# Expert layers of a 16-sequence hybrid network: tiles that gather their rows by token number

## The edit

Normalised rows are kept in SBUF (`xn`) and stored once, in token order, to a DRAM table `tokens`. The normalising and scoring stage becomes one unrolled pass: the statistics of 16 tiles at a time, half of the scaling on ScalarE, two PSUM banks for the transposes. Behind the slots, an inverse table (slot to token) is made: two one-hot tables for each of the 64 picks (tile of 75, lane of 128), the first weighted by the token number on ScalarE, and 64 matmuls that sum into one PSUM bank. The scatter stage is gone. In the loop, GpSimd gathers each slot tile's rows from `tokens` by the table's column, in place of SP's plain load. The zero fill of the old table at the start of the program is gone too.

```diff
-                def body(g, u):                                    # the scatter stage, on GpSimd
-                    for t in range(G):
-                        pool.wait_ge(staged.sem, staged.at(g, t + 2))
...
-                        for r in range(2):
-                            pool.indirect_dma_start(
-                                slots_in.rearrange("t p d -> (t p) d"),
-                                bass.IndirectOffsetOnAxis(slot_now[:, u, t, r:r + 1], 0),
-                                rows_in[:, u, t, :], None).then_inc(scattered.sems[u], 16)
...
+                    for half in range(2):                          # normalising, VectorE
+                        for t in range(half * HALF, (half + 1) * HALF):
+                            dve.bn_stats(stats[:, t, :], x[:, t, :]).then_inc(stat_done, 1)
+                        for t in range(half * HALF, (half + 1) * HALF):
+                            dve.wait_ge(stat_done, t + 1)
+                            dve.bn_aggr(mv[:, t, :], stats[:, t, :]).then_inc(mv_done, 1)
+                    for t in range(0, TILES, 2):
+                        dve.wait_ge(powered, 5 + 4 * (t // HALF))
+                        dve.tensor_scalar(xn[:, t, :], x[:, t, :], mv[:, t, 0:1], rstd[:, t:t + 1],
+                                          ALU.subtract, ALU.mult).then_inc(scaled_v, 1)
...
+                    for c in range(CHUNKS):                        # the same, TensorE
+                        pe.wait_ge(scaled_v, (c + 1) * CT // 2)
+                        pe.wait_ge(scaled_s, (c + 1) * CT // 2)
...
+                        for t in range(CT):
+                            last = pe.transpose(turn_bank[c % 2][:, t * P:(t + 1) * P], xn[:, c * CT + t, :], ident[:])
+                        last.then_inc(tr_done, 1)
+                        if c > 0:
+                            scores(c - 1)
...
+                    for c in range(CHUNKS):                        # one-hot tables, VectorE
+                        u = c % 2
+                        if c > 1:
+                            dve.wait_ge(mapped, c - 1)
+                        for hot, of, at, count in ((hot_tile, tile_at, tile_f, M0.TABLE_TILES),
+                                                   (hot_lane, lane, lane_f, P)):
+                            dve.tensor_tensor(hot[:, u, :, :], of[:].unsqueeze(1).to_broadcast([P, PICKS, count]),
...
+                                              ALU.is_equal).then_inc(hot_done, 1)
...
+                    for c in range(CHUNKS):                        # the inverse table, TensorE
+                        pe.wait_ge(hot_done, 2 * c + 2)
+                        pe.wait_ge(weighted, (c + 1) * CT)
+                        for n in range(PICKS):
+                            last = pe.matmul(ps_n[:, 0:M0.TABLE_TILES], hot_lane[:, c % 2, n, :],
+                                             hot_tile[:, c % 2, n, :], start=(c == 0 and n == 0),
+                                             stop=(c == CHUNKS - 1 and n == PICKS - 1))
+                        last.then_inc(mapped, 1)
...
+                for j in range(SLOT_TILES + 2):                    # the loop's rows, GpSimd
+                    pool.wait_ge(row_tr.sem, row_tr.at(j - 2, 1))
+                    pool.sem_inc(turns, 1)
+                    pool.indirect_dma_start(row[:, j % 2, :], None, tokens.rearrange("t p d -> (t p) d"),
+                                            bass.IndirectOffsetOnAxis(source[:, j:j + 1], 0)
+                                            ).then_inc(loaded.sems[j % 2], 16)
...
-                def load(j, u):                                    # the loop's rows before, SP
-                    sp.wait_ge(row_tr.sem, row_tr.at(j - 2, 1))
-                    sp.dma_start(row[:, u, :], slots_in[j]).then_inc(loaded.sems[u], 16)
```

More of the change, by code:

```diff
@@ L345, in feed_forward @@
         ctx.clear(nc)
[L348 to L354, removed]
 def early(group):
@@ L370, with routed_experts @@
     TABLE_TILES = SLOT_TILES + 3
[L371 to L383, removed]
+def routed_experts(nc, name, x, ident, w1, w3, w2, gate_w, consts, tokens, slots_out, slot, share, loaded):
+    E, EH, EB, SLOT_TILES = M0.E, M0.EH, M0.EB, M0.SLOT_TILES
+    order, upper, ones, tile_at, lane, token_at = consts
     with Phase() as ctx:
@@ L395, in signal @@
             return Signal(sem(n), per)
-        ps_g = ps("ps_g", [P, CT, E])
+        ps_g = ps("ps_g", [P, TILES, E])
         ps_a = [ps(f"ps_a{i}", [P, EH]) for i in range(2)]
@@ L400, in routed_experts @@
         ps_n = ps("ps_n", [P, CW])
-        norm = Norm(nc, ctx, name, x, ident, CT, ps=ps_n)
         score = sb("score", [P, TILES, E])
-        moments = sb("moments", [P, TILES + CT, 2])
-        rstds = sb("rstds", [P, TILES + CT])
         expert = sb("expert", [P, M0.TABLE_TILES], I32)
[L409 to L466, removed]
@@ new lines, in routed_experts, with tmp, _, evict @@
+        source = sb("source", [P, M0.TABLE_TILES], U32)
+        xn = sb("xn", [P, TILES, D])
+        turns, token_stored = sem("turns"), sem("token_stored")
+        stat_done, mv_done, powered = sem("stat_done"), sem("mv_done"), sem("powered")
+        scaled_v, scaled_s = sem("scaled_v"), sem("scaled_s")
+        tr_done, xT_done, score_mm = sem("tr_done"), sem("xT_done"), sem("score_mm")
+        with ExitStack() as local:
+            def tmp(n, shape):
+                return local.enter_context(nc.sbuf_tensor(f"{name}_{n}", shape, F32))
+            stats = tmp("stats", [P, TILES, 6])
+            mv = tmp("mean_var", [P, TILES, 2])
+            veps, less, rstd, shift, power = (tmp(n, [P, TILES]) for n in ("veps", "less", "rstd", "shift", "power"))
+            xT = tmp("xT", [P, 2, CW])
+            turn_bank = (ps_n, ps_b[1])
+            HALF = TILES // 2
+            with nc.Block() as block:
+                @block.vector
+                def _(dve):
+                    for half in range(2):
[8 more added lines that the diff above has]
+                                          ALU.subtract, ALU.mult).then_inc(scaled_v, 1)
+                    dve.wait_ge(score_mm, CHUNKS)
+                    dve.tensor_copy(score[:], ps_g[:])
+                @block.gpsimd
+                def _(pool):
+                    pool.memset(power[:], -0.5).then_inc(powered, 1)
+                    for half in range(2):
+                        at = slice(half * HALF, (half + 1) * HALF)
+                        pool.wait_ge(mv_done, (half + 1) * HALF)
+                        pool.tensor_scalar(veps[:, at], mv[:, at, 1], LN_EPS, None, ALU.add).then_inc(powered, 1)
+                        pool.tensor_scalar(less[:, at], mv[:, at, 0], -1.0, None, ALU.mult).then_inc(powered, 1)
+                        pool.wait_ge(powered, 3 + 4 * half)
+                        pool.tensor_tensor(rstd[:, at], veps[:, at], power[:, at], ALU.pow).then_inc(powered, 1)
+                        pool.wait_ge(powered, 4 + 4 * half)
+                        pool.tensor_tensor(shift[:, at], less[:, at], rstd[:, at], ALU.mult).then_inc(powered, 1)
+                @block.scalar
+                def _(act):
+                    def evict(c):
+                        act.wait_ge(tr_done, c + 1)
+                        if c > 1:
+                            act.wait_ge(score_mm, c - 1)
+                        act.activation(xT[:, c % 2, :], turn_bank[c % 2][:], ACT.Copy).then_inc(xT_done, 1)
+                    for c in range(CHUNKS):
+                        for t in range(c * CT + 1, (c + 1) * CT, 2):
+                            act.wait_ge(powered, 5 + 4 * (t // HALF))
+                            act.activation(xn[:, t, :], x[:, t, :], ACT.Identity, bias=shift[:, t:t + 1],
+                                           scale=rstd[:, t:t + 1]).then_inc(scaled_s, 1)
+                        if c > 0:
+                            evict(c - 1)
+                    evict(CHUNKS - 1)
+                @block.tensor
+                def _(pe):
+                    def scores(c):
+                        pe.wait_ge(xT_done, c + 1)
+                        for t in range(CT):
+                            last = pe.matmul(ps_g[:, c * CT + t, :], xT[:, c % 2, t * P:(t + 1) * P], gate_w[:],
+                                             start=True, stop=True)
+                        last.then_inc(score_mm, 1)
+                    for c in range(CHUNKS):
+                        pe.wait_ge(scaled_v, (c + 1) * CT // 2)
+                        pe.wait_ge(scaled_s, (c + 1) * CT // 2)
+                        if c > 1:
+                            pe.wait_ge(xT_done, c - 1)
+                        for t in range(CT):
+                            last = pe.transpose(turn_bank[c % 2][:, t * P:(t + 1) * P], xn[:, c * CT + t, :], ident[:])
+                        last.then_inc(tr_done, 1)
+                        if c > 0:
+                            scores(c - 1)
+                    scores(CHUNKS - 1)
+                @block.sync
```

(86 more changed lines are left out.)

## The computation

```python
x = x + _L0_ffn_ref(_layernorm(x, axis=-1), L0_ffn_gate_w, L0_ffn_w1, L0_ffn_w2, L0_ffn_w3)   # twice, with an attention between

def _L0_ffn_ref(x, gate_w, w1, w2, w3):          # 8 experts, 512 hidden
    xt = x.reshape(-1, dim)                       # 4096 tokens x 128
    scores = jnp.einsum('td,ed->te', xt, gate_w)
    probs = jax.nn.softmax(scores, axis=-1)
    expert_weights, expert_indices = jax.lax.top_k(probs, 2)
    expert_weights = expert_weights / expert_weights.sum(-1, keepdims=True)
    x1 = jax.nn.silu(jnp.einsum('ti,eoi->teo', xt, w1))
    x3 = jnp.einsum('ti,eoi->teo', xt, w3)
    expert_outs = jnp.einsum('teo,eio->tei', x1 * x3, w2)
    sel = jnp.take_along_axis(expert_outs, expert_indices[:, :, None], axis=1)
    return jnp.einsum('tai,ta->ti', sel, expert_weights)
```

## The kernel as it stood

| | value |
|---|---|
| median of three runs | 3673.41 us |
| profiled execution, its time | 3670.99 us |
| its span | 3669.2 us |
| mean granted TensorE clock | 0.821 |
| PE busy | 2711.6 us (74%) |
| DVE busy | 2276.3 us (62%) |
| ACT busy | 1717.8 us (47%) |
| POOL busy | 1384.0 us (38%) |
| DMA moved | 61.66 MB, mean 17 GB/s |

### One profiled run, no edit

The page is one execution under the profiler, slowest core; times in us unless marked ns, Lnnn a source line. Parts: engine busy times, 40 slices in busy tenths (PEclk is TensorE's granted clock), DMA queues, the critical chain, the costliest instruction groups (busy, mean ns, idle before and its releaser), DMA issues. The chain is left out here.

```text
span 3669.2 us, 66824 instructions
## 1 busy us (share of the span) xinstructions
PE 2711.6 (74%) x15772; PEld 2037.8 (56%) x15773; DVE 2276.3 (62%) x7419; ACT 1717.8 (47%) x4681; POOL 1384.0 (38%) x1758
## 2 busy tenths in 40 slices
PE   4777777762499464069868888888788888888878
PEld 2555555551488353068745555555366666666665
DVE  4767777764244354334355555554589999889964
ACT  3555555540133111023345555552257777777742
POOL 2222222214300343510056776772155555545421
PEclk7777777775799776589969888989689999989989
DMA  5000000000111101111100000001000000000000
GB/s 166 1 1 1 1 1 1 1 1 24 41 39 40 30 26 12 34 40 41 52 10 7 7 8 6 7 6 38 0 1 0 1 0 1 1 0 1 0 0 23
DMA packets 74238, 61.66 MB, mean 17 GB/s; under 512 B 11620, under 2 KB 66628, under 8 KB 73511
## 3 DMA queue, kind: packets, MB, share of 16 engines
q1 hardware_dynamic: 65448, 42.00, 3.9%
q0 software_dynamic: 8576, 17.58, 1.8%
HBM read 34.70 MB, written 24.84 MB: 16 GB/s over the span
## 5 line engine op out<-in xcount | busy, mean ns | idle before, releaser
L1896 POOL TENSOR_SCALAR grp_e<-grp_e,grp_inverse 128x256 f32<-128x256 f32 (+1 forms) x512 | 381.6, 764 | 152.6 <-DVE grp_inverse L2114 152.0
L2015 ACT ACTIVATE grp_e<-grp_s_all,grp_low 128x256 f32<-128x256 f32 (+1 forms) x512 | 229.3, 449 | 251.4 <-DVE grp_low L2094 248.3
L2094 DVE CUSTOM_DVE_ANT_0 grp_s_all<-grp_ps_s,grp_table 128x256 f32<-128x256 f32 (+1 forms) x512 | 172.9, 355 | 99.0 <-PE grp_ps_s L1947 75.5
L682 PE MATMUL moe_ps_n<-ident,moe_row 128*128 128x128 f32 x148 | 44.9, 303 | 245.8 <-DMA moe_row<-slots_in 244.9
L749 DVE TENSOR_TENSOR moe_hiddenT<-moe_silu,moe_ps_b 128x512 f32<-128x512 f32 x146 | 100.3, 687 | 198.4 <-PE moe_ps_b L690 191.1
L1947 PE MATMUL grp_ps_s<-grp_xT,grp_qT 64*128 64x256 f32 (+1 forms) x1024 | 172.3, 418 | 35.0 <-DVE grp_low L2094 34.3
L2430 POOL TENSOR_TENSOR spec_dT<-spec_xT_a 128x255 f32<-128x255 f32 x64 | 56.7, 885 | 370.9 <-ACT spec_xT_a L2583 357.7
L1109 PE MATMUL mix_ps_t<-ident,mix_p_all 128*128 128x128 f32 x384 | 114.3, 357 | 108.6 <-DVE mix_p_all L1377 108.1
L1087 PE MATMUL mix_ps_s<-mix_kx,mix_qT 128*128 128x144 f32 (+1 forms) x532 | 185.2, 442 | 9.3 <-ACT mix_qT L1196 8.6
L1202 ACT ACTIVATE mix_p_all<-mix_s_all,mix_low_all 128x128 f32<-128x128 f32 (+1 forms) x265 | 119.4, 451 | 151.8 <-DVE mix_low_all L1318 151.1
L743 DVE COPY moe_up_w<-moe_w 128x512 f32 x296 | 112.8, 423 | 116.9 <-issue 63.6
(11 more groups left out here) (367 smaller groups left out, 8262.0 us busy)
## 6 DMA issues: line engine op xcount, KB each, us to landing
moe_row<-slots_in SPq DMA_DIRECT2D x150, 64.0 KB, 1.7
slots_out<-moe_out SPq DMA_DIRECT2D x144, 64.0 KB, 1.5
slots_in<-zeros SPq DMA_DIRECT2D x1, 4800.0 KB, 18.5
moe_w<-in_moe_w SPq DMA_DIRECT2D x2, 2048.0 KB, 9.9
slots_in<-moe_rows_in,moe_slot_now POOLq DMA_INDIRECT x128, 2.2
out<-x SPq DMA_DIRECT2D x1, 2048.0 KB, 8.7
one_found<-slots_out,one_slot_now POOLq DMA_INDIRECT x76
grp_found<-slots_out,grp_slot_now POOLq DMA_INDIRECT x64
```

Source lines behind the costliest of these rows:

```text
L1896: pool.tensor_scalar(e[:, t, h, 0:keys(t)], e[:, t, h, 0:keys(t)], inverse[:, t, h:h + 1], None, ALU.mult).then_inc(shared.sem, 1)
L2015: act.activation(e[:, t, h, 0:keys(t)], s_all[:, h % 4, 0:keys(t)], ACT.Exp, bias=low[:, t, h:h + 1], scale=-1.0, accum_out=total[:, t, h: ...
L2094: dve.tensor_tensor_reduce(s_all[:, h % 4, 0:keys(t)], ps_s[score_bank(t, h // 2, fronted)][h % 2][:, 0:keys(t)], table[:, h, P * t:P * t ...
```

## Forecast, written ahead of the run

In the expert layers the stages were taken to run one after another, each length counting in full. Terms of -86 + 20 - 13 - 19 = -98 us a layer, -196 in all, gave 3477 us, range 3440 to 3520.

## Measured

New time over old: 0.944, so faster.

| | before | after |
|---|---|---|
| median of four runs each | 3672.36 us | 3472.56 us |
| lowest to highest | 3667.44 to 3680.31 us | 3465.84 to 3477.95 us |
| ratio, 95% interval | | 0.944, 0.941 to 0.9471 |
| profiled span | 3669.2 us | 3466.8 us |

What follows compares the result with a forecast made beforehand.

Steps and rivals of the forecast that it cites:

- the scatter's length counts in full: Between routing and expert loop: the 88 us scatter goes, block change and first gather add about 2 us; -86 us a layer.
- its load is issued late, behind the stores on SP: Expert loop: transposes wait for late row loads; a gather issued at the transpose lands in time; -19 us a layer.
- The inverse table costs 20 us: Behind routing: VectorE's eight chunks make 16 us, TensorE keeps step, filling and draining make it +20 us a layer.
- Scoring falls from 42 to 29 us: Normalising and scoring, unrolled: statistics about 11 us, then TensorE limits at about 1.8 us a chunk; -13 us a layer.
- The smaller gain that was held likelier: Table and scoring: TensorE at the slow clock throughout costs some 20 us more a layer, 3517 us; likelier than slower.
- The way to a slower kernel: Expert loop: gathers take longer than two tiles; at 5 us more a tile, about 4200 us; chance of slower 0.02.

## Review

### Why the prediction was right in its sum, and where its terms were not

The forecast was 3477 us (3440 to 3520); 3472.56 us was measured. The main cause is that the scatter stage is gone. The kernel before spent 92 us a layer between the end of routing and the loop's first transpose, in which TensorE did nothing; the changed kernel spends 4.3 us there. Taking the scatter stage alone out of the kernel before (its loop then works on zeros) took 177 of the 200 us off. What else changed is two gains, read from the stages: of 62 us in the loops and 24 us in scoring, less 57 us for the inverse table.

**The stages run one after another, so the scatter's length counts in full: -86 us a layer.** Right. It was -87.6 us. The 88 us from which it was worked out ran from the scatter's first issue to the loop's first load. GpSimd's 64 issues, at about 1.26 us each, make 81 us of them; the other 7 us lie between the end of the last issue and that load. Without the scatter the loop's first load started 0.7 us after the end of routing, so nearly all of these 7 us went with the scatter too. What fills them the trace doesn't say.

**The loop loses some 19 us a layer because its load is issued late, behind the stores on SP: -19.** The mechanism was right and the size was not: -31.3 us a layer (-35.9 in the first, -26.7 in the second). With nothing but these plain loads moved to GpSimd's queue, the kernel before fell by 66 us, and its loops to 206.9 and 205.4 us. The step that failed was taking the cost of a wait from the idle time that the profile puts down to it. In the middle of the first loop of the kernel before two tiles in turn took 3.61 and 3.01 us from transpose to transpose; without the wait they take 2.79 each. One wait thus cost 3.61 + 3.01 - 2 x 2.79 = 1.04 us, where the timeline puts 0.63 us of idle time down to it. TensorE's busy time in the first loop is 218.5 us before and 205.0 after (218.9 and 205.7 in the second), for the same 1818 instructions at practically the same granted clock (0.98 to 0.99), so the missing part stood in the profile as work. Of the 0.4 us or so that a wait cost beyond its idle time, 0.22 us stands in the starts behind it: on average the first group of products started 0.24 us after the transpose and the second 0.99 us after the first, against 0.11 and 0.89 us where there was no wait. The rest, about 0.17 us, is in the recorded end of the last product ahead of the wait: a group of products is recorded with 1.06 us, but in the dense loop the next work starts 0.89 us after its start. The Trainium skill (Perfetto Trace Analysis, the section on the Tensor Engine Instruction) says that the profiler estimates the end of a matmul rather than observing it. That can bear on this last part alone; the larger part is in starts.

**The inverse table costs 20 us, since TensorE keeps step with VectorE at the loop's speed: +20.** Failed: +28.6 us a layer. VectorE's 0.78 and 1.22 us a chunk came as forecast. But TensorE ran the 128 matmul instructions at a granted clock of 0.50, the 1.2 GHz level, in 27.6 us, and VectorE waited for it about 1.5 us a chunk:

```profile
854.01 27.56 PE L627 MATMUL moe_ps_n<-moe_hot_tile,moe_hot_lane 128*128 128x75 f32 x128 [12.73 <-ACT moe_hot_tile L613]
...
861.12 0.78 DVE L587 TENSOR_TENSOR moe_hot_tile<-tile_at,moe_tile_f 128x600 f32<-128x600 f32 x1 [1.49 <-PE moe_ps_n L627]
```

The speed had been taken from the loop, which is granted 0.99. With 52 unneeded products in the idle 12 us ahead of the table, the same instructions were granted 1.00 and took 16.7 us, and routing with the table cost 18.2 us more than routing alone. That is close to the 20 us that was forecast, so the clock was what this term had wrong.

**Scoring falls from 42 to 29 us: -13.** The total held (30.2 us, -12.1; put into the kernel before by itself, the new pass took the same 30.18 us), with two errors that nearly cancel. Scaling starts 8.3 us after the first statistics, not 11, since GpSimd works on the first half's moments beside VectorE's second half. A chunk on TensorE takes 2.45 us, not 1.8, and this stage too is granted 0.50; how much of the difference is the clock's was not tried here:

```profile
816.12 1.09 PE L469 MATMUL moe_ps_n<-ident,moe_xn 128*128 128x128 f32 x4
817.01 1.71 PE L459 MATMUL moe_ps_g<-moe_gate,moe_xT 128*128 128x8 f32 x8
```

So that the sum came within 5 us of the measured time is in part luck: over two layers the loops gave about 25 us more than forecast and the tables cost 17 us more.

**The smaller gain that was held likelier, TensorE at the slow clock through table and scoring, 20 us more a layer and 3517 us in all, came about in its condition and not in its price.** Both stages were granted 0.50. The table cost 8.6 us a layer more than forecast, and scoring, as a whole, 1 us more; the loops' larger gain outweighed both.

**The way to a slower kernel, gathers held up on GpSimd beside VectorE's copies, did not come about.** In the middle of the loop a gather starts 1.06 us after its transpose; it takes 0.95 us at the median and lands 2.6 us after its issue, at most 3.9. That makes about 3.7 us at the median, where 3.5 were forecast, within the two tiles of 2.79 us. The changed loops are as long as those with plain loads from GpSimd's queue (206.3 and 206.9 against 206.9 and 205.4 us). The Trainium skill (SBUF — State Buffer, "SBUF: two separate sides") says that a DMA issued by GpSimd cannot write its descriptors while VectorE runs an fp32 SBUF copy. In this loop such copies run for 0.76 us a tile. Of the gathers of the first loop, past its first two, the 34 that start while a copy runs take 1.04 to 1.08 us and the 38 others 0.95. That fits a short hold-up, though no run tried it by itself, and the two kinds alternate with the two row buffers. It is some 0.1 us a gather, and it is hidden: no transpose past a loop's start waits for a gather.

### What to carry to other kernels

Price a wait in a pipelined TensorE loop by the period from one start to the next against an undisturbed period, not by the idle time put down to it: here that was 0.63 us of 1.04. Take the speed of new matmuls from a stretch that is granted the same clock as the one they will run in: what stands behind a pause of 12 us was granted half of what the dense loop was. And before a table is restructured to speed up a loop, look at which queue its loads stand in: a third of the whole gain (66 of 200 us) was to be had by moving one load from SP's queue to GpSimd's.

### What the runs showed of the hardware that was not expected

The table's 128 matmul instructions kept whichever clock they began with, in both layers. Begun after 12.7 us of idleness, they were granted 0.50 for all of their 27.6 us, though TensorE was busy without a gap. Begun straight after 13.8 us of other products (13.2 us in the second layer), within which the granted clock rose from 0.50 to 1.00, they were granted 1.00 throughout, though there were now waits of about half a microsecond after every second chunk.

A plain 64 KB load from GpSimd's queue landed in 2.1 us, one from SP's queue in 1.7, and the indirect gather of the same size in 2.6.
